# Preparing the state-space scan: low-rank product in halves, softplus block by block, bias added later

## The edit

- The low-rank product and the rows of B and C are computed in two halves of 256 tokens, the first between the norms' transposes; DR is copied in halves.
- Abs, Exp and Ln run for one channel block after the other; before, each function ran over all four.
- delta is max(z, -b) + ln(1 + exp(-|z + b|)) and lacks the bias b; U gets it in its own operation, and DA through the bias operand of its Exp, from a table AB = A * b made once.
- The first state's scaled rows are made in two halves of channels, the first from blocks 0 and 1 alone.
- The split of the rows of C into three bf16 parts moves from VectorE to GpSimd.
- All 14 expert blocks run within the scan, at states n with block n - 2 ending; none runs in the preparation or behind the scan.

```diff
-                pe.wait_ge(b_g, NM)
-                pe_block_x(pe, 0)
             down(NM - 1)
...
         def pe_C_prep(pe, experts):
-            if experts:
-                pe_block_up(pe, 0, 0, NK)
-            for i in range(NT):
-                pe_norm(pe, 2, i)
-            t_emptied(pe, ("norm", 2, NT - 1))
+            def low_rank(h):
+                half = slice(2 * P * h, 2 * P * (h + 1))
+                for k in range(NK):
+                    last = pe.matmul(ps[:, 2, half], wx[:, k], XNT[:, k, half], start=(k == 0), stop=(k == NK - 1),
+                                     skip_group_check=True)
+                last.then_inc(c_dr, 1)
+
+            def rows(h):
+                half = slice(2 * P * h, 2 * P * (h + 1))
+                for k in range(NK):
+                    last = pe.matmul(ps[0:96, 3, half], wbc[:, k], XNT[:, k, half], start=(k == 0), stop=(k == NK - 1),
+                                     skip_group_check=True)
+                last.then_inc(c_bc, 1)
+
+            pe.wait_ge(b_g, NM)
+            pe_norm(pe, 2, 0)
+            pe_norm(pe, 2, 1)
+            t_emptied(pe, ("norm", 2, 1))
+            low_rank(0)
+            pe_norm(pe, 2, 2)
+            rows(0)
+            pe_norm(pe, 2, 3)
+            t_emptied(pe, ("norm", 2, 3))
+            pe.wait_ge(c_drs, 1)
+            low_rank(1)
             pe.wait_ge(x_added, 2 * NT)
-            for k in range(NK):
-                last = pe.matmul(ps[:, 7], wx[:, k], XNT[:, k], start=(k == 0), stop=(k == NK - 1))
-            last.then_inc(c_dr, 1)
-            for k in range(NK):
-                last = pe.matmul(ps[0:96, 5], wbc[:, k], XNT[:, k], start=(k == 0), stop=(k == NK - 1))
-            last.then_inc(c_bc, 1)
-            if experts:
-                pe_block_t(pe, 0)
-            pe.wait_ge(c_drs, 1)
+            pe.wait_ge(c_drs, 2)
             for j in range(NK):
                 pe.matmul(ps[:, z_bank(j)], wdt[:, tile(j)], DR[:], start=True, stop=True).then_inc(c_z, 1)
-            if experts:
-                pe_block_x(pe, 1)
-                pe_block_down(pe, 0)
-
-            pe.wait_ge(c_rb, 1)
-            for i in range(NT):
-                last = pe.transpose(ps[:, 7, i * 32:(i + 1) * 32], RB[:, tile(i)], ident[0:32, 0:32])
-            last.then_inc(c_bt, 1)
-            if experts:
-                pe_block_up(pe, 1, 0, NK)
-
+            rows(1)
             for j in range(NK):
                 pe.wait_ge(c_u, j + 1)
                 for i in range(NT):
                     last = pe.transpose(ps[:, z_bank(j), tile(i)], U[:, j, tile(i)], ident)
                 last.then_inc(c_ut, 1)
-            if experts:
-                pe_block_t(pe, 1)
+                if j == 1:
+                    pe.wait_ge(c_rb, 1)
+                    for i in range(NT):
+                        last = pe.transpose(ps[:, 2, i * 32:(i + 1) * 32], RB[0:32, tile(i)], ident[0:32, 0:32])
+                    last.then_inc(c_bt, 1)
...
-            pe.wait_ge(c_ub, NT * (n + 1))
-            if u < 2:
-                pe.wait_ge(c_ut_out, NK)
+            pe.wait_ge(c_ub, NT * (n + 2) if u else NT)
+            if u == 0:
+                pe.wait_ge(c_ut_first, 2)
+            elif u == 1:
+                pe.wait_ge(c_rb, 1)
+                pe.wait_ge(c_bt_out, 1)
             else:
                 pe.wait_ge(c_scan, u - 1)
...
+            pe_C_b(pe, 0)
+            pe_C_b(pe, 1)
             pe_C_row(pe, 0)
-            if experts:
-                pe_block_down(pe, 1)
-            pe_C_b(pe, 0)
-            if experts:
-                pe.wait_ge(m_y, 2)
-            pe_C_b(pe, 1)
             for n in range(NS):
-                up = experts and 2 <= n < NB
-                down = experts and 2 <= n - 1 < NB - 2
+                up = experts and 0 <= n - 1 < NB
+                down = experts and 0 <= n - 2 < NB
                 if up:
-                    pe_block_up(pe, n, 0, 2)
-                if experts and 2 <= n + 1 < NB:
-                    pe_block_x(pe, n + 1)
+                    pe_block_up(pe, n - 1, 0, 2)
+                if experts and n < NB:
+                    pe_block_x(pe, n)
                 if n + 1 < NS:
                     pe_C_b(pe, 2 * n + 2)
                 if n:
                     pe_C_row(pe, n)
                 if up:
-                    pe_block_up(pe, n, 2, 3)
+                    pe_block_up(pe, n - 1, 2, 3)
                 if down:
-                    pe_block_t(pe, n - 1)
+                    pe_block_t(pe, n - 2)
                 if up:
-                    pe_block_up(pe, n, 3, NK)
+                    pe_block_up(pe, n - 1, 3, NK)
                 if down:
-                    pe_block_down(pe, n - 1)
+                    pe_block_down(pe, n - 2)
                 if n + 1 < NS:
                     pe_C_b(pe, 2 * n + 3)
...
         def v_C_prep(v, experts):
+
             if not experts:
                 for j in range(3):
                     v.wait_ge(quant_stored[j], 16 * ((NM - 1 - j) // 3 + 1))
-            v.wait_ge(c_rb, 1)
-            rows = ps[0:96, 5]
-            v.tensor_copy(BCS[:], rows).then_inc(c_split, 1)
-            v.wait_ge(c_split, 1)
-            v.tensor_tensor(R1[:], rows, BCS[:], ALU.subtract).then_inc(c_split, 1)
-            v.wait_ge(c_split, 2)
+
+            def delta(j):
+
+                v.wait_ge(c_ln, j + 1)
+                v.scalar_tensor_tensor(DL[:, j], ps[:, z_bank(j)], NBD[:, j:j + 1], U[:, j], ALU.max,
+                                       ALU.add).then_inc(c_delta, 1)
+                v.wait_ge(c_delta, j + 1)
+                v.scalar_tensor_tensor(U[:, j], DL[:, j], cst("bdt")[:, j:j + 1], XNT[:, j], ALU.add,
+                                       ALU.mult).then_inc(c_u, 1)
+
+            delta(0)
+            delta(1)
+            if experts:
+                xs_all_sent(v)
+            for j in range(2):
+                v.wait_ge(c_ut, j + 1)
+                v.tensor_copy(UT[:, :, tile(j)],
+                              ps[:, z_bank(j)].rearrange("p (i d) -> p i d", i=NT)).then_inc(c_ut_first, 1)
+            v.wait_ge(c_bt, 1)
+            v.tensor_copy(BT[:], ps[:, 2, 0:P].rearrange("p (i n) -> p i n", i=NT)).then_inc(c_bt_out, 1)
+            delta(2)
+            delta(3)
+
+        def p_split(p):
+
+            p.wait_ge(c_rb, 1)
+            p.tensor_copy(BCS[:], RB[:]).then_inc(c_split, 1)
+            p.wait_ge(c_split, 1)
+            p.tensor_tensor(R1[:], RB[:], BCS[:], ALU.subtract).then_inc(c_split, 1)
+            p.wait_ge(c_split, 2)
             for p0 in (32, 64):
-                v.tensor_copy(BCS[p0:p0 + 32], R1[p0:p0 + 32]).then_inc(c_split, 1)
-            v.wait_ge(c_split, 4)
-            v.tensor_tensor(R1[64:96], R1[64:96], BCS[64:96], ALU.subtract).then_inc(c_split, 1)
-            v.wait_ge(c_split, 5)
-            v.tensor_copy(BCS[64:96], R1[64:96]).then_inc(c_split, 1)
-            if experts:
-                block_ht(v, v.tensor_copy, 0)
-            for j in range(NK):
-                v.wait_ge(c_abs, j + 1)
-                v.tensor_scalar(DL[:, j], ps[:, z_bank(j)], cst("bdt")[:, j:j + 1], 0.0, ALU.add,
-                                ALU.max).then_inc(c_relu, 1)
-            if experts:
-                block_xt(v, v.tensor_copy, 1)
-                block_y(v, v.tensor_copy, 0)
-            v.wait_ge(c_bt, 1)
-            v.tensor_copy(BT[:], ps[:, 7, 0:P].rearrange("p (i n) -> p i n", i=NT)).then_inc(c_bt_out, 1)
-            for j in range(NK):
-                v.wait_ge(c_ln, j + 1)
-                v.wait_ge(c_relu, j + 1)
-                v.tensor_tensor(DL[:, j], DL[:, j], U[:, j], ALU.add).then_inc(c_delta, 1)
-                v.wait_ge(c_delta, j + 1)
-                v.tensor_tensor(U[:, j], DL[:, j], XNT[:, j], ALU.mult).then_inc(c_u, 1)
-            if experts:
-                v_block(v, 1)
+                p.tensor_copy(BCS[p0:p0 + 32], R1[p0:p0 + 32]).then_inc(c_split, 1)
+            p.wait_ge(c_split, 4)
+            p.tensor_tensor(R1[64:96], R1[64:96], BCS[64:96], ALU.subtract).then_inc(c_split, 1)
+            p.wait_ge(c_split, 5)
+            p.tensor_copy(BCS[64:96], R1[64:96]).then_inc(c_split, 1)
...
         def s_C_prep(s, experts):
-            if experts:
-                s_block_tanh(s, 0)
-            for i in range(NT):
-                s_copy_bank(s, ("norm", 2, i), XNT[:, :, tile(i)])
-            s.wait_ge(c_dr, 1)
-            s.copy(DR[:], ps[:, 7]).then_inc(c_drs, 1)
-            if not experts:
-                for j in range(3):
-                    s.wait_ge(quant_stored[j], 16 * ((NM - 1 - j) // 3 + 1))
-            s.wait_ge(c_bc, 1)
-            s.copy(RB[:], ps[0:32, 5]).then_inc(c_rb, 1)
-
+            for h in range(2):
+                for i in (2 * h, 2 * h + 1):
+                    s_copy_bank(s, ("norm", 2, i), XNT[:, :, tile(i)])
+                half = slice(2 * P * h, 2 * P * (h + 1))
+                s.wait_ge(c_dr, h + 1)
```

(164 more changed lines are left out.)

## The computation

```python
xz = jnp.einsum('btd,rd->btr', x, W_xproj)          # rank 128, then 16 + 16 rows B and C
delta_r, B_mat, C_mat = xz[..., :r], xz[..., r:r + n], xz[..., r + n:]
delta = jax.nn.softplus(jnp.einsum('btr,dr->btd', delta_r, W_dt) + b_dt)
A = -jnp.exp(A_log)                                 # 512 channels x 16 states
dA = jnp.exp(delta[..., None] * A)
Bu = delta[..., None] * B_mat[:, :, None, :] * x[..., None]
def step(h, inp):
    dA_t, Bu_t, C_t = inp
    h = dA_t * h + Bu_t
    y = jnp.sum(h * C_t[:, None, :], axis=-1)
    return (h, y)
return y + x * D_param
```

## The kernel as it stood

| engine or line | what | busy us | mean ns |
|---|---|---|---|
| TensorE | all matmuls | 1931.0 (84%) | |
| VectorE | all | 1410.9 (61%) | |
| ScalarE | all | 952.7 (41%) | |
| GpSimd | all | 738.8 (32%) | |
| L1273 VectorE | scan, x128 | 292.5 | 2285 |
| L1284 VectorE | times the row of C, x120 | 143.2 | 1196 |
| L1848 GpSimd | sum Y, x120 | 282.7 | 2358 |
| L1634 ScalarE | decay, x256 | 170.3 | 715 |
| L659 TensorE | low-rank product, x32 | 25.5 | 973 |
| L668 TensorE | delta products, x32 | 14.4 | 592 |
| L1611 ScalarE | Abs, x16 | 11.0 | 687 |
| L1617 ScalarE | table load, x4 | 5.1 | 1283 |

### One profiled run, no edit

One profiled execution on the slowest core, in us unless ns is written; L12 is line 12 of the kernel. 1 busy time (PEld: TensorE's weight loads), 2 busy tenths in 40 slices (PEclk: granted clock), 3 DMA queues, 4 the chain that ended last, 5 costly groups with the idle time before them and its releaser, 6 DMA issues. The chain is left out here.

```text
span 2300.5 us, 27353 instructions
## 1 busy us (share of the span) xinstructions
PE 1931.0 (84%) x9178; PEld 1258.3 (55%) x9178; DVE 1410.9 (61%) x2231; ACT 952.7 (41%) x1661; POOL 738.8 (32%) x1085
## 2 busy tenths in 40 slices
PE   4978664898989797798989889699898989699886
PEld 2446343695447464496446556387445746369442
DVE  3765598464553599475554489667365469857311
ACT  1411673361232586262141388154141278346021
POOL 1145166432120056371210036472211016653201
PEclk9989555998999998898999999799899989799898
DMA  7336000000123164211032246210121328310583
GB/s 280 110 113 216 0 0 1 1 2 19 67 103 110 60 217 136 96 34 39 37 121 80 70 163 222 91 38 19 56 92 57 118 80 272 128 28 29 211 275 118
DMA packets 54736, 224.76 MB, mean 98 GB/s; under 512 B 6080, under 2 KB 6080, under 8 KB 46272
## 3 DMA queue, kind: packets, MB, share of 16 engines
q1 hardware_dynamic: 49472, 206.15, 25.5%
q0 software_dynamic: 5120, 16.78, 2.2%
HBM read 183.32 MB, written 39.58 MB: 97 GB/s over the span
## 5 line engine op out<-in xcount | busy, mean ns | idle before, releaser
L1848 POOL TENSOR_TENSOR Y<-Y,HC 128x1024 f32<-128x1024 f32 x120 | 282.7, 2358 | 334.6 <-DVE HC L1284 334.6
L1273 DVE TENSOR_TENSOR_SCAN HS<-DA,ps 128x1024 f32<-128x1024 f32 x128 | 292.5, 2285 | 40.0 <-ACT DA L1634 28.2
L908 PE MATMUL ps<-ring,XBT 128*128 128x512 f32 x384 | 189.0, 605 | 3.7 <-DVE YB L1344 3.7
L1634 ACT ACTIVATE DA<-DL,AN 128x511 f32<-128x511 f32 x256 | 170.3, 715 | 27.6 <-DVE HS L1273 26.3
L1723 ACT ACTIVATE PD<-ps,NMX 128x128 f32<-128x128 f32 (+3 forms) x256 | 134.4, 528 | 93.9 <-DVE NMX L1420 89.5
L1420 DVE TENSOR_REDUCE NMX<-ps 128x1 f32<-128x128 f32 (+3 forms) x256 | 124.8, 489 | 72.4 <-PE ps L770 71.7
L509 PE MATMUL ps<-ring,XNT 128*128 128x512 f32 x384 | 167.7, 596 | 0.9 <-ACT VA L1574 0.9
L788 PE MATMUL ps<-V,PTD 128*128 128x33 f32 x1280 | 163.9, 261 | 0.0
L788 PEld LDWEIGHTS ps<-V,PTD 128*128 128x128 f32 x1280 | 162.5, 192 | 0.0
L624 PE MATMUL ps<-XNH,tern 128*128 128x512 f32 x352 | 145.0, 412 | 13.2 <-DVE tern L1186 7.0
L1763 POOL TENSOR_SCALAR RS<-MV 128x1 f32<-128x1 f32 x64 | 21.9, 342 | 398.8 <-DVE MV L992 398.7
(11 more groups left out here) (230 smaller groups left out, 4011.3 us busy)
## 6 DMA issues: line engine op xcount, KB each, us to landing
ring<-experts_dram SPq DMA_DIRECT2D x48, 1024.0 KB, 5.2
tern<-tern_q SPq DMA_DIRECT2D x33, 768.0 KB, 4.2
ring<-experts_dram SPq DMA_DIRECT2D x48, 512.0 KB, 6.0
RAW<-tern_dram SPq DMA_DIRECT2D x22, 768.0 KB, 4.9
XB<-xg SPq DMA_DIRECT2D x56, 256.0 KB, 5.9
yg<-YB SPq DMA_DIRECT2D x56, 256.0 KB, 5.5
ring<-wqkv_dram SPq DMA_DIRECT2D x4, 3072.0 KB, 10.6
tern_q<-tern SPq DMA_DIRECT2D x11, 768.0 KB, 7.2
```

What stands on the lines that cost most here:

```text
L908: last = pe.matmul(ps[:, g_bank(b)], XBT[:, b % 2, k], weights(b)[:, k * C:(k + 1) * C], start=(k == 0), stop=(k == NK - 1), skip_group_ch ...
L1273: v.tensor_tensor_scan(HS[:, q].rearrange("p j t -> p (j t)"), DA[:, q].rearrange("p j t -> p (j t)"), ps[:, 2 * q:2 * q + 2].rearrange("p ...
L1634: s.activation(DA[:, u % 2, jj, 1:T], DL[:, j, 1:T], ACT.Exp, scale=AN[:, j * NS + n:j * NS + n + 1]).then_inc(c_da, 1)
L1848: p.tensor_tensor(y, y, HC[:, q], ALU.add).then_inc(c_y, 1)
```

## Timing with the edit

Slower: a run takes 0.72% more time than it did.

The changed kernel takes 2315.73 us (median of four runs, 2314.95 to 2318.17) against 2299.32 us before (four runs, 2297.85 to 2301.57): a ratio of 1.0072, with a 95% interval of 1.0055 to 1.009. It is slower by 16 us. The traced execution took 2314.95 us, with a span of 2313.2 us.

A forecast was written before the change was run, and what follows sets the result against it. One chain through TensorE, ScalarE and VectorE bounds the part ahead of the scan, gapless VectorE the scan; +5.6 us in three steps and about +2.5 us in the first sum to +19 us: 2317 us, range 2302 to 2331.

The forecast's parts named there:

- The eight loads: ScalarE, per step: eight table loads where two stood, seven ahead of the first scan, 9 us with the gaps.
- one table for both functions: Strongest way to a faster kernel: Exp and Ln share a table, first scan 15.4 us after the delta products, about 2284 us.
- The shorter way to the delta products: Ahead of the scan: the delta products begin 2.5 us earlier, though the rearranged low-rank matmuls may be as slow.
- The later third scan: In the scan: the third scan waits 0.9 us more, for the full second state.
- The blocks in the scan: In the scan: four more expert blocks, in periods of 4.11 us against 3.52 us without, add 2.4 us.
- the end: End of the stage, bound by GpSimd's sum: gains 0.3 us.
- The sum: Touched stage: +5.6 us for each of three expert steps, about +2.5 us for the first step, +19 us in all.

## Afterwards

### Why the kernel got slower, and where the prediction missed

**The main cause.** Exp and Ln use different tables in this kernel, and ScalarE loads a table (1.28 us) at each change from one to the other. By function, a step had one load ahead of Ln, and one later. In the last step of the kernel before, the later one cost nothing, since ScalarE waited for TensorE behind it (L1617 is Ln, L1529 the tanh of an expert block):

```profile
1855.87 1.28 ACT L1617 ACT_TABLE_LOAD   x1
...
1859.37 1.28 ACT L1529 ACT_TABLE_LOAD   x1
...
1861.79 0.38 ACT L1529 ACTIVATE ETB<-ps 128x256 f32<-128x256 f32 x1 [1.14 <-PE ps L908]
```

By channel block, a step has eight loads, all between the delta products and the first scan, with nothing beside them to hide behind. With Ln replaced by Exp, so that the results are others but no load is left and every instruction, size and wait stays, the kernel takes 2271.73 us. It is 44 us faster than the changed kernel; by the traces 41 us of that lie in the four preparations, 10.3 us in each. With the three functions put back to one after the other over all blocks, the changed kernel takes 2295.08 us, faster than the 2299 us of before; the order by block alone, put into the kernel before, makes it 2335.88 us. That each function now waits for the one before it on the same block is no cause: without loads the first scan came 14.46 us after the delta products, against 20.30 us with the functions one after the other and two loads. The strongest rival cause is the four more expert blocks in the scan. They cost 2.3 us per step, less than the shorter way to the delta products gives (4.9 us).

The Trainium skill says this as a rule, to batch activation calls by table set (ScalarE: Activation LUTs, section "Table sets: the hidden batching unit"); the trace agrees, with 4.45 us for a block against 1.92 us without loads. The same section of the Trainium skill names a set that has both exp and ln; no run here used one, and the loads between Ln and Exp show that the sets in use don't share the two.

**The eight loads were forecast.** The prediction read from the first step of before, where a load stood ahead of an Exp that followed Ln, that Ln's table doesn't serve Exp. It expected the first scan 24.6 us after the delta products; it came 24.77 us after them. One detail is off: it put seven of the eight loads ahead of the first scan, and all eight stood there, the last ahead of the decay's Exp. Its sum names no price for the decays and the rows behind the softplus, so whether 24.6 us held the eighth load can't be told. The way to a faster kernel that it named was one table for both functions, with the first scan 15.4 us after the delta products; no run had such a table, but without loads 14.46 us were measured.

**The shorter way to the delta products was mis-sized.** The prediction gave it 2.5 us; it measured 4.88 us. It allowed for a split low-rank product as slow as the whole one had been, 6.46 us. The first half was slow: 3.45 us, and the third norm's transposes, whose data lay ready at 1846.90, began behind it at 1849.94. But the second half took 1.99 us. The windows of the two halves (busy us of PE, PEld, DVE, ACT, POOL with counts, then the granted clock, DMA share, GB/s) show why:

```profile
1846.66:1850.11 3.45, 3.45 (x10) 2.78 (x11) 0.78 (x2) 0.00 (x0) 0.94 (x3) 0.57 0.00 0
1853.38:1855.37 1.99, 1.99 (x8) 1.44 (x8) 0.00 (x0) 0.00 (x0) 0.00 (x0) 1.00 0.00 0
```

The granted clock was 0.57 in the first and 1.00 in the second; in the kernel before it was 0.57 over the whole product's 6.46 us. As slow as the first, the second half would have taken 1.5 us more, so by this estimate its speed accounts for 1.5 of the 2.4 us that were missed. The rest stays open, since the prediction didn't say how it came by 2.5 us. From the last norm's copy to the delta products it is 2.6 us now, where it was 10.0 us; that copy ends 2.5 us later than it did, counted from the FFN's first sum.

**The later third scan did not come.** Forecast as +0.9 us, it is 0: in steps two to four the third scan starts 7.69 us after the first in both kernels. The step that failed held that the third scan would wait that much longer for ScalarE's rows of the second state. The second scan waited instead, as it had before (1.81 us now, 1.87 us then). Now it waited for TensorE, whose eight transposes took 1.97 us and had themselves waited for the first state's second half of rows. ScalarE went on meanwhile with the second state's rows, and the third scan waited only 0.20 us, for the decay behind them.

**The blocks in the scan and the end.** Four more blocks were priced at 2.4 us, and the scan is 2.27 us longer: right. Four more periods from scan to scan take 4.10 us instead of 3.52 us. The end of the scan stage was to gain 0.3 us and gained nothing (8.38 and 8.37 us).

**The sum.** Forecast as +5.6 us for an expert step and +2.5 us for the first, the touched stage measured +2.69 us and +1.33 us: 9.4 us in all, about half of the 19 us forecast. The total, 2317 us against 2315.73 us measured, came out closer than its terms, and that is luck: the other 7 us lie where the prediction had no term. The spans of the two traced executions differ by 12.7 us, 3.3 us more than the touched stage does; 2.6 us of that lie ahead of it, in a stretch that ends anywhere from 226.3 to 230.9 us. The medians differ by 16.4 us, because the traced execution of the kernel before, at 2302.25 us, lay 2.9 us above its median and that of the changed kernel 0.8 us below. Runs of one kernel spread over 3 to 7 us. What made the untouched stages longer is not shown.

### What to carry to other kernels

Before ScalarE's functions are reordered for latency, look in the trace for the table loads between them: a finer interleaving multiplies the loads, and on a path that waits for ScalarE each one counts in full. Here the dependent order by block was the better pipeline once the loads were gone, and the worse one with them. And an engine's program order carries such a delay on: work that stands behind the delayed instruction waits too. With the order by block alone put into the kernel before, six more loads of 1.28 us (7.7 us) held the first scan up by 8.5 us in the steps with expert blocks, and by 6.4 us in the first step, which has none.

### What the runs showed of the hardware

- A change of table cost 1.29 us on a path where ScalarE was never idle, the load's 1.28 us and next to nothing around it: without the eight loads of a step the first scan came 10.31 us earlier. In the changed kernel's last step an Exp ended at 1858.42, the load ran from 1858.43 to 1859.71, and Ln began at 1859.73. The Trainium skill (ScalarE: Activation LUTs, "What ACT_TABLE_LOAD costs") adds a drain and comes to about 2.66 us for a switch; eight switches for 10.31 us don't show it here, and the measurement decides.
- The decay's Exp takes 807 ns since its bias comes from a table in memory, and took 715 ns without. The same section of the Trainium skill gives about 93 ns for such an operand, and the trace agrees with 92 ns. ScalarE has 23.6 us more to do by it over the 256 decays, and the periods within the scan, which VectorE sets, stayed at 3.52 and 4.10 us.
- An untouched stage took longer in one trace than in another without any change in its work. In the kernel with the functions put back, the way from Y to the next step took 371.5 us, against 369.0 us in the changed kernel. About 1.2 us of that were lost between 20 and 32 us behind Y, as the windows of both from 10 us behind Y on show (busy us of PE, PEld, DVE, ACT, POOL with counts, then the granted clock, DMA share, GB/s). The changed kernel:

```profile
1480.06:1490.06 10.00, 4.75 (x15) 2.94 (x14) 4.11 (x8) 0.00 (x0) 3.25 (x10) 0.50 0.00 0
1490.06:1502.06 12.00, 11.32 (x31) 5.73 (x30) 0.64 (x2) 2.30 (x5) 0.00 (x0) 0.95 0.00 0
```

  The one with the functions put back:

```profile
1460.82:1470.82 10.00, 4.75 (x15) 2.94 (x14) 4.12 (x8) 0.00 (x0) 3.26 (x10) 0.50 0.00 0
1470.82:1482.82 12.00, 11.32 (x28) 5.62 (x27) 0.00 (x0) 1.27 (x3) 0.00 (x0) 0.85 0.00 0
```

  Both ran at the lower level (1.2 GHz) in the first stretch, in which TensorE was busy for 4.75 of 10 us, and both were then busy 11.32 of 12 us. The clock's mean was 0.95 in one and 0.85 in the other: it rose later, and fewer matmuls got done (28 against 31). The other 1.4 us were lost near 136 us behind Y, where the mean granted clock from 130 to 140 us behind Y was 0.83 in the kernel with the functions put back and 1.00 in the changed one. So part of a gain in one stage was given back in the next. One trace of each kernel was kept; whether every execution loses this time is not shown.
